# ScalarE writes the ones of the bias rows, GpSimd's queue loads the adapter's second factor of batches 0 to 2, and the second x is issued ahead of the first adapter, in a chain of four adapted linear layers

### Which function is being tuned?

```python
def l0(x): # ids0 (8,), values 6..15
    h = einsum('bsd,brd->bsr', x, lora_A_w[ids0])           # rank 16
    return einsum('bsd,od->bso', x, base_weight) + base_bias \
         + einsum('bsr,bor->bso', h, lora_B_w[ids0])
def l1(x): return einsum('bsi,boi->bso', x, L1_weight[ids1])
def l2(x): return einsum('bij,bkj->bik', x, L2_weight[ids2])
def l3(x):
    return einsum('bsi,oi->bso', x, W) + b \
         + coeff[:, None, None] * einsum('bsi,bio->bso', x, 2 * mask - 1)
x = x + l0(x); x = x + l1(x); x = x + l2(x); x = x + l3(x)   # float32
```

### What does the change do?

ScalarE, not GpSimd, writes 1.0 into rows 96 to 127 of h_stack, ahead of its first rounding of x. GpSimd's queue, not SyncE's, issues the three copies of the second factor for batches 0, 1 and 2: batches 0 and 1 after the four additions of the identity to the base weight, batch 2 behind the rest of batch 0. The broadcast load of the last bias (bias3) goes behind the third rest. SyncE issues x of batch 1 right after the base weight, before it waits for the ids. These three batches have semaphores of their own.

```diff
--- before.py
+++ after.py
@@ -104,6 +104,8 @@
         w2_rows_ld = [sem(f"w2_rows_ld{k}") for k in range(C)]
         x_ld = [sem(f"x_ld{s}") for s in range(2)]
         a_ld = [sem(f"a_ld{s}") for s in range(2)]
+
+        b_first_ld = [sem(f"b_first_ld{s}") for s in range(2)]
         b_ld = [sem(f"b_ld{s}") for s in range(2)]
         w1_ld = [sem(f"w1_ld{s}") for s in range(2)]
         w2_ld = [sem(f"w2_ld{s}") for s in range(2)]
@@ -235,6 +237,8 @@
                 i = index(0, b, lora_a.shape[0])
                 before(sp, a_tp, b - 1)
                 sp.dma_start(a_raw[b % 2][:], lora_a[bass.ds(i, 1)].rearrange("a r d -> (a r) d")).then_inc(a_ld[b % 2], 16)
+                if b < 3:
+                    return
                 before(sp, b_tp, b - 1)
                 for q in range(3):
                     sp.dma_start(b_raw[b % 2][q * Q:(q + 1) * Q],
@@ -290,9 +294,9 @@
             load_x(0)
             for k in range(C):
                 load_rows(base_raw, base_w, k, base_ld)
+            load_x(1)
             sp.wait_ge(ids_ld[0], 16)
             load_lora(0)
-            load_x(1)
             sp.wait_ge(ids_ld[1], 16)
             load_first(w1_raw[0], w1, 1, w1_rows_ld)
             load_lora(1)
@@ -341,8 +345,6 @@
                                     pattern=[[-1, P]], channel_multiplier=1).then_inc(ident_ok, 1)
             pool.dma_start(bias0[:], base_b.rearrange("(a b) -> a b", a=1)).then_inc(bias0_ld, 16)
             pool.wait_ge(ident_ok, 1)
-            nc.gpsimd.memset(h_stack[3 * Q:P].bitcast(F32), 1.0).then_inc(ones_ok, 1)
-            pool.wait_ge(ones_ok, 1)
             pool.dma_start(coeff_all[:], coeff.rearrange("(a b) -> a b", a=1).broadcast_to([P, NB])).then_inc(coeff_ld, 16)
 
             def add_diag(raw, k, ok):
@@ -368,13 +370,24 @@
                 nc.gpsimd.tensor_tensor(part, b_t[0:Q].rearrange("q k p -> q p k"), part.bitcast(F32),
                                         ALU.subtract).then_inc(b_lo_ok, 1)
 
+            def load_b(b):
+                i = pool.value_load(ids[0:1, b:b + 1], min_val=0, max_val=lora_b.shape[0] - 1)
+                before(pool, b_tp, b - 1)
+                for q in range(3):
+                    pool.dma_start(b_raw[b % 2][q * Q:(q + 1) * Q],
+                                   lora_b[bass.ds(i, 1)].rearrange("a (p k) r -> (a p) k r", k=KB)).then_inc(b_first_ld[b % 2], 16)
+
             for k in range(C):
                 pool.wait_ge(base_ld[k], 16)
                 add_diag(base_raw, k, base_diag_ok)
-            pool.dma_start(bias3[:], b3.rearrange("(a b) -> a b", a=1).broadcast_to([P, D])).then_inc(bias3_ld, 16)
+            pool.wait_ge(ids_ld[0], 16)
+            load_b(0)
+            load_b(1)
             b_rest(0)
+            load_b(2)
             b_rest(1)
             b_rest(2)
+            pool.dma_start(bias3[:], b3.rearrange("(a b) -> a b", a=1).broadcast_to([P, D])).then_inc(bias3_ld, 16)
             for k in range(C):
                 pool.wait_ge(w3_ld[k], 16)
                 add_diag(w3_raw, k, w3_diag_ok)
@@ -459,6 +472,8 @@
                     nc.scalar.activation(sign_bank(c), mask_raw[b % 2][:, c], ACT.Identity,
                                          scale=coeff_two[:, b:b + 1], bias=coeff_neg[:, b:b + 1]).then_inc(cs_ok, 1)
 
+            act.wait_ge(ident_ok, 1)
+            nc.scalar.activation(h_stack[3 * Q:P], ident[3 * Q:P], ACT.Copy, scale=0.0, bias=1.0).then_inc(ones_ok, 1)
             x_round(0, 0)
             act.wait_ge(bias0_ld, 16)
             nc.scalar.activation(bias0_hi[:], bias0[:], ACT.Copy).then_inc(bias_hi_ok, 1)
@@ -586,7 +601,7 @@
                                         lora_at[:, :, :, 0:R].bitcast(F32), ALU.subtract).then_inc(a_lo_ok, 1)
 
             def b_turn(b):
-                dve.wait_ge(b_ld[b % 2], 3 * 16 * (b // 2 + 1))
+                dve.wait_ge(*((b_first_ld[b % 2], 3 * 16 * (b // 2 + 1)) if b < 3 else (b_ld[b % 2], 3 * 16 * (b // 2 - 1 + b % 2))))
                 before(dve, b_lo_ok, b)
                 nc.vector.transpose(b_t[:], b_raw[b % 2][:].unsqueeze(2).broadcast_to([3 * Q, KB, 2, R])).then_inc(b_tp, 1)
 
```

### Where does the old version spend its time?

How to read it: one execution, slowest core, us unless ns; L and a number is a source line. 1 busy time by engine, 2 the same in 40 slices (tenths; PEclk the granted TensorE clock), 3 DMA queues, 4 the chain that set the end, 5 groups by cost and what they waited for, 6 DMA issues and landing times.

```text
span 157.8 us, 2442 instructions
## 1 busy us (share of the span) xinstructions
PE 141.7 (90%) x700; PEld 107.1 (68%) x700; DVE 106.8 (68%) x176; ACT 95.4 (60%) x148; POOL 71.1 (45%) x48
## 2 busy tenths in 40 slices
PE   6599999999968829999997999999979999998893
PEld 6478868777832617857886588668965887684571
DVE  0460675699568599669646998597478994898721
ACT  3453855475496677667837757975566488557310
POOL 5423030085353943994380308980910369705000
PEclk9955999999999995999999999999999999999999
DMA  5888699999969999999999999999999981010011
GB/s 167 256 256 276 218 193 261 240 256 303 181 231 224 185 186 214 219 372 297 188 313 172 252 199 284 386 225 232 255 219 246 276 299 69 17 49 0 0 69 68
DMA packets 34035, 32.94 MB, mean 209 GB/s; under 512 B 2214, under 2 KB 27814, under 8 KB 32998
## 3 DMA queue, kind: packets, MB, share of 16 engines
q1 hardware_dynamic: 33808, 32.51, 87.3%
q0 software_dynamic: 144, 0.27, 0.8%
q10 hardware_dynamic: 70, 0.00, 0.0%
HBM read 30.68 MB, written 2.10 MB: 208 GB/s over the span
## 4 chain that ended last, share of the span: by engine, by line
PE 71%; DVE 12%; ACT 5%; issue 5%; DMA 3%; POOL 2%; SPq 1%; ACTq 0%; DVEq 0%; POOLq 0%
PE ps L850 12%; PE ps L780 12%; PE ps L773 8%; PE ps L774 8%; PE ps L775 8%; PE ps_xt L735 7%; DMA base_raw<-_L_cond_base_weight_dram 3%; PE ps_wt L719 2%; DVE x_lo L552 2%; DVE w_t L561 2%; PE ps_wt L729 2%; PE ps_lora L788 2%; DVE w_lo L581 2%; DVE m L611 2%; PE ps_lora L787 2%
## 5 line engine op out<-in xcount | busy, mean ns | idle before, releaser
L356 POOL TENSOR_TENSOR w_lo<-w_t,w_hi 128x1024 fp32r<-128x1024 f32 x22 | 52.0, 2387 | 33.1 <-ACT w_hi L418 33.0
L850 PE MATMUL ps<-m,x_t 128*128 128x512 f32 x56 | 26.9, 605 | 2.6 <-DVE m L611 2.1
L368 POOL TENSOR_TENSOR b_stack<-b_t,b_stack 32x512 fp32r<-32x512 f32 x8 | 12.4, 1556 | 35.1 <-ACT b_stack L442 35.1
L552 DVE TENSOR_TENSOR x_lo<-ps_xt,x_hi 128x512 fp32r<-128x512 f32 x24 | 16.3, 688 | 17.2 <-ACT x_hi L407 17.1
L418 ACT ACTIVATE w_hi<-w_t 128x1024 fp32r<-128x1024 f32 x24 | 24.3, 1047 | 3.5 <-DVE w_t L561 3.5
L611 DVE TENSOR_TENSOR m<-ps_wt,w_t 128x512 f32<-128x512 f32 x32 | 21.1, 666 | 2.0 <-ACT ps_wt L459 1.9
L561 DVE STREAM_TRANSPOSE w_t<-w_own 128x512 f32<-128x512 f32 x32 | 20.5, 678 | 0.0
L735 PEld LDWEIGHTS ps_xt<-ident,x_n 128*128 128x128 f32 x128 | 16.3, 161 | 6.0 <-issue 3.9
L735 PE MATMUL ps_xt<-ident,x_n 128*128 128x128 f32 x128 | 20.2, 285 | 0.1
L850 PEld LDWEIGHTS ps<-m,x_t 128*128 128x128 f32 x56 | 9.7, 190 | 12.9 <-issue 8.3
L407 ACT ACTIVATE x_hi<-ps_xt 128x512 fp32r<-128x512 f32 x24 | 14.1, 596 | 5.6 <-PE ps_xt L735 5.4
(11 more groups left out here) (100 smaller groups left out, 242.7 us busy)
## 6 DMA issues: line engine op xcount, KB each, us to landing
w_own<-in_L_cond_weight_dram SPq DMA_DIRECT2D x48, 256.0 KB, 7.8
base_raw<-in_L_cond_weight_dram SPq DMA_DIRECT2D x16, 256.0 KB, 9.3
mask_own<-in_mask_Bx4096x_ik_dram SPq DMA_DIRECT2D x4, 1024.0 KB, 9.8
w_raw<-in_mask_Bx4096x_ik_dram SPq DMA_DIRECT2D x4, 1024.0 KB, 8.3
x_n<-in_x_dram SPq DMA_DIRECT2D x8, 256.0 KB, 8.1
out_dram<-y_n SPq DMA_DIRECT2D x7, 256.0 KB, 8.8
base_raw<-_L_cond_base_weight_dram SPq DMA_DIRECT2D x4, 256.0 KB, 5.0
w_raw<-in_L_cond_W_dram SPq DMA_DIRECT2D x4, 256.0 KB, 6.1
```

Of the source, the lines that this page charges most:

```text
L356: nc.gpsimd.tensor_tensor(lo[:, a:e], t_[:, a:e], hi[:, a:e].bitcast(F32), ALU.subtract).then_inc(lo_ok, 1)
L552: nc.vector.tensor_tensor(xl(l, b)[:], xt_bank(l)[:], xh(l, b)[:].bitcast(F32), ALU.subtract).then_inc(x_lo_ok[l], 1)
L850: last = nc.tensor.matmul(layer3_bank(b), x3_t[b % 2][:, c], m3[b % 2][:, c], start=(c == 0), stop=(c == C - 1))
```

### What were the times without the change?

| what | value |
|---|---|
| median of 3 runs | 159.73 us (159.22 to 161.18) |
| the profiled execution's own time | 159.92 us |
| its span in the trace | 157.8 us |
| mean granted TensorE clock | 0.968 |
| busy PE, DVE, ACT, POOL | 141.7, 106.8, 95.4, 71.1 us |
| chain that ended last | PE 71%, DVE 12%, ACT 5%, issue 5%, DMA 3%, POOL 2% |
| DMA on that chain | base_raw alone, 3% |
| DMA moved | 32.94 MB, mean 209 GB/s |

### What did the forecast say?

The prediction took TensorE's order in the first 17 us, up to batch 0's closing matmul, to set the end. It added a 1.7 us loss there to 159.7 for 161.4 us, range 159.4 to 163.6.

### Faster or slower?

The kernel now needs 3.8% more time.

The changed kernel takes 165.61 us (median of 4 runs, 164.58 to 167.34), the kernel before beside it 159.47 us (159.17 to 161.18). The ratio is 1.0375 with a 95% interval of 1.031 to 1.044: about 6.0 us slower. The trace of the changed kernel is of its longest execution (167.34 us, span 165.6), so some of its 7.8 us over the span of before belongs to that execution, and a ratio leaves such executions of either kernel out, so it can differ a little from the quotient of the two medians.

A forecast was written before the change was run, and what follows sets the result against it.

The forecast's parts named there:

- Early weights and an early x gain nothing: SyncE's loads, batches 0 to 2: weights and second x some 2 us sooner, given nothing, as the chain waits for none.
- The factor lands near 15 us and its rest is ready near 18.5: Batch 0's second factor: 3.45 us from data to rest; closing matmul near 18.5 us against 16.75, a loss of 1.7 us.
- the estimate: Batch 0's second factor on GpSimd: last issue starts near 10.5 us, 4.4 us to land, data near 15 us.
- the first term: TensorE's low clock behind its idle time in batch 0: about 2 us, outside the sum of 161.4 us.
- a slower case beside the sum: TensorE, idle before batch 0's closing matmul, falls to the low clock: about 2 us more, giving 163.5 us.
- the second term: The last bias moved behind GpSimd's third rest: the prediction gave this no cost; its sum added only 1.7 us.
- Nothing downstream gives it back: Behind batch 0's closing matmul: TensorE, ScalarE's output and all later work move with it; no slack recovers the 1.7 us.

### Why the prediction missed: right place and cause, and a sum that held one cost of several

**The main cause.** The change makes GpSimd issue the adapter's second factor of batch 0 behind its four additions to the base weight. TensorE needs it for the matmul that closes layer 0 of batch 0, and every engine works in a fixed order, so all later work moves with that matmul. Its last copy was issued at 12.93 us in the changed kernel; before, the three copies began at 4.52 us and took 1.29 us to issue. With that load alone moved to GpSimd in the kernel before, the time rose from 159.09 to 162.89 us (ratio 1.0231, interval 1.0162 to 1.03). With that load alone put back in the changed kernel, whose own ratio is 1.0375, the ratio fell to 1.0139 (1.005 to 1.0228).

**Early weights and an early x gain nothing: held.** TensorE had turned the second x without a wait, and no load but the base weights was on the chain of waits. With x put back behind the first adapter factor the kernel still took 164.76 us, a ratio of 1.0381. That they cost nothing either is not shown (see what stays open).

**The factor lands near 15 us and its rest is ready near 18.5: held in three traces, not in that of the changed kernel.** The data came at 14.84 us with the one load moved in the kernel before, at 14.47 with x in its old place and at 15.30 with work put into TensorE's wait; the closing matmul started at 18.39 and 18.01 in the first two, and the rest of the factor was ready at 18.82 in the third. In the profiled execution of the changed kernel it came at 19.13 and the matmul at 22.67. Three things add up there: the last addition ended at 10.41 us and not at 8.63; 2.5 us passed from there to the last issue, where the estimate allowed 1.9; and the landing took 6.2 us, where the median of two bias loads, 4.4 us, had been taken. Those two loads are not alike: the 3.5 us is a 2 KB load issued at 1.72 us, the 5.2 us a 256 KB load issued at 8.93, in the stretch where the factor would go out. The three other traces had 4.1, 3.8 and 4.2 us, so the estimate fits them. The 6.2 lies beyond either load, and so does the 5.8 us that the last copy took when GpSimd issued it at 7.2 us, behind its first addition.

**The low clock was named and left out of the sum: the first term missed.** The prediction saw that TensorE might be granted less clock behind the idle time, and priced it at about 2 us, but only as a slower case beside the sum. It is part of the likely case. In the three traces in which TensorE stood idle for 4.21, 4.28 and 4.61 us, the turns of twelve w1 blocks behind the wait took 2.49, 2.77 and 2.76 us, against 1.48 before, and the way from the output of batch 0 to that of batch 1 was 1.15, 1.6 and 1.4 us longer. The mean granted clock was 0.67 of full in the four microseconds behind the wait of the changed kernel, and 0.65, then 0.50, with x in its old place. In the five other traces the twelve turns took 1.47 or 1.48 us: three had no wait there, one a wait of 2.30 us, and in one 30 transposes of the identity filled a wait that would have been about 2 us (estimated from the end of TensorE's own work, 16.91 us, and of the rest of the factor, 18.82 us). The kernel before has a place of this kind too: behind a wait of 3.70 us ahead of 58.30 us it was granted 0.60 from 60 to 64 us. So at this place the low clock goes with the long waits in all eight traces. It is not shown that only a long wait brings it: the kernel before was also granted 0.58 from 8 to 12 us, behind 1.83 us without work and few matmuls ahead of them. And a wait of 4 us with work put into it was not measured. That the idle time is the cause is well supported and not strictly shown. The Trainium skill, "TensorE: Matmul & The Clock Gate", section "What's actually happening", says that a monitor of how busy the array has been sets its clock to 1.2 or 2.4 GHz; the three traces with the long waits agree with that.

**The moved last bias was not priced: the second term missed.** The diff puts the issue of the last bias (0.57 us of GpSimd) behind the third rest, in front of GpSimd's additions to w3 and its half of the w1 of batch 1. That half starts only 0.57 us before VectorE's subtraction for the other half, where it had started 1.17 us before. VectorE's subtraction ends 1.07 to 1.09 us after GpSimd's in both kernels (45.49 and 46.56 us in the changed kernel, 37.74 and 38.83 before), so it takes 2.90 us and not 2.32, and TensorE waits 0.95 us for it and not 0.37. With the bias issued early again and the factor back on SyncE it took 2.33 us, and the distance from the output of batch 1 to that of batch 2 shrank by 0.6 us, to what it was before. The Trainium skill, "SBUF — State Buffer", section "Who interferes with whom", says that a VectorE instruction with two SBUF inputs contends with a GpSimd instruction that reads SBUF, over a shared port pair that is locked by one of them; these ends, tied to each other, agree with that.

**"Nothing downstream gives it back": held.** The loss at batch 2, 7.74 us in the profiled execution, is 7.8 us at the end.

**What adds up.** The single load cost 3.7 us, low clock included, and the moved bias 0.6. The whole change without these two left a ratio of 1.0083 (1.0043 to 1.0122), 1.3 us. Together that is 5.6 us of the 6.0 measured, with an interval of 1.1 us to either side on the first, 0.6 on the last and 1.0 on the whole. The forecast had 1.7 and a top of its range near 4.

**What stays open.** The 1.3 us have no shown cause. The base weights are a candidate. With x issued right behind them, the fourth addition to that weight ended at 10.41, 9.11, 9.64, 8.57 and 9.66 us in five traces; with x in its old place at 8.63, 8.15 and 8.21 us in three. So the early x may hold the base weights up by about 1 us. In the trace of the changed kernel with the factor back on SyncE and the bias early, the first output was 1.07 us late, with base weights 1.01 us late and no wait ahead of the closing matmul. But moving x back in the changed kernel did not change the time beyond its interval of about 1% to either side, and x early by itself was not tried in the kernel before. A second candidate is the clock further on: in the same trace TensorE had the low clock sooner between batches 2 and 3, which cost 0.9 us. Whether that comes from the change or varies from execution to execution is not known. The ones on ScalarE and the earlier weights were not tried alone either.

### What carries over to other kernels?

Before a load moves to another queue, work out when that queue's engine can issue it, not only what the old queue saves: this one moved from 4.5 us to 11.9 us to free 1.3 us of an engine that nothing waited for. If a move leaves TensorE idle for some microseconds (4.2 to 4.6 here), put the clock behind the gap into the sum, not into the tail of the range. Then follow each displaced small instruction to its new neighbours too: half a microsecond in front of GpSimd's work lengthened VectorE's by the same amount.

### What did the runs show of the hardware that was not expected?

- A small transfer in a busy stretch takes long, and varies. The last copy of the 32 KB factor from GpSimd's queue landed 6.2 us after its issue in the changed kernel, 3.8 to 4.2 us in three other traces, and 5.8 us when it was issued behind GpSimd's first addition. The 2 KB row from SBUF to SBUF took 4.6 us before, 6.4 in the changed kernel, 6.1 with the factor's load behind the first addition (where it was the last thing TensorE waited for) and 3.9 with the factor back on SyncE.
- GpSimd stood 1.5 us without busy work between its last addition and the first copy of the factor (the load of the id into a register lies there), and then needed 0.5 us for each copy.
- A faster TensorE ahead of a late load only waits longer. With x in its old place TensorE kept full clock from 8 to 16 us (0.58 and 0.57 before) and was through its own work by 13.7 us, three microseconds sooner than before. It waited 4.28 us for the factor, and was then granted 0.65 and 0.50 of full clock.
